# Spectral stage: the forward transform of a frequency in one piece of 256 columns, sharing two PSUM banks with the backward transform

## The chip, the cores and the metric

The kernel runs on one core of a Trainium2 chip (trn2). The metric is the device time of one execution in microseconds; the lower the better. The time before is the median of three runs.

## The reference

A small network of two "metaformer" layers on an image batch x[4, 128, 64, 64] (fp32). Layer 0 is a Mamba block (two selective scans over 4096 tokens) and a mixture of experts; layer 1 is a recurrent convolution that sweeps over the image in four directions, and a spectral filter. Only the last one matters here. Cut to its core:

```python
U_plus  = irfft(rfft(phi) * rfft(u))[:sl]          # each of 16 filters k, each channel d, n = 8192
U_minus = irfft(rfft(phi) * rfft(u * sgn))[:sl] * sgn
out = einsum('btkd,k,kde->bte', U_plus, sigma**0.25, Mpp) + einsum('btkd,k,kde->bte', U_minus, sigma**0.25, Mpm)
```

It is a causal long convolution: per frequency, the 128 channels of an image are multiplied by a complex 128 x 128 matrix that is a sum over filters.

## The kernel before, in words

The program is a sequence of stages that follow one another with all engines joined in between: load, layer norms, Mamba, projection, experts, sweep, the autoregressive part, the filters' and the signal's first transform, then `spectral_stage` (line 1636) and `inverse_stage` (line 1907). The change touches `spectral_stage` alone.

A sequence of 4096 is cut in 32 blocks of 128 (FREQS = 32). The stage's outer loop runs over i = 0..31, called a frequency here. Each holds 128 sub-frequencies in two halves (h = 0, 1) of 64. The work of one frequency:

- **Build.** For each half, 128 matmuls (96 x 128, bf16, 16 groups of 8, line 1808) make the complex matrices of the 64 sub-frequencies from `phi` and `m_stack`, in the PSUM buffer `g_bank` (4 banks, two groups of 8 at a time). ScalarE copies the even groups (line 1844), VectorE the odd ones (line 1827) to `g` in SBUF; the next build of that parity waits for the copy (`g_act`, `g_dve`).
- **Forward** (`forward`, lines 1783 and 1784). The signal `a` of the frequency times sine and cosine tables `fwd`: 8 fp32 matmuls per piece, which the profile shows as 16 instructions, since an fp32 matmul is two. Before, there are two pieces, p = 0 and 1, each with 128 columns (32 sub-frequencies of each half and part), in `x_bank` (one bank). Piece 0 stands in half 0 at pair 10, piece 1 in half 1 at pair 2. VectorE's `copy_x(i, p)` (lines 1854 and 1856) takes each piece to `x`, after the copy of g for c = 11 of half 0 and for c = 3 of half 1.
- **Apply** (line 1771). Each matrix g times its 16 columns of x, in `y_bank` (2 banks), 16 groups per half, one half late: while half 0 of frequency i is built, half 1 of frequency i-1 is applied, and while half 1 of i is built, half 0 of i is applied. So half 0 of the builds ends with the y of frequency i-1: ScalarE's `keep_y` (line 1836) stored the first part, VectorE's `add_y` (line 1864) adds the second, in four quarters j = 0..3 after the copies of c = 3, 7, 11 and 15.
- **Move y.** SP, the DMA queue that issues every transfer, works in a fixed order in each frequency: load `inv`; write y to DRAM in two halves of 4 transfers (line 1699; half k waits for `y_added`, two quarters each); wait for all of them to land (`wait_y`); load phi of the next frequency; load `y_t` in two transfers (line 1710), which transposes y through DRAM; load `a` and `fwd` of the next frequency (lines 1691 and 1692, waiting for `x_made`); store z; load the second phi.
- **Backward** (`backward`, lines 1794 and 1795). `y_t` times `inv`: two pieces (pair 0 and 1), each 4 fp32 matmuls of 256 columns (8 instructions), both in the same `z_bank` (one bank), in half 1 at pairs 8 and 12. Piece 0 waits for `inv_loaded` and `y_loaded`. VectorE's `copy_z` (line 1871) takes each to `z` after the copies of c = 9 and 13.

TensorE's order is written out by hand: for every pair of groups, 16 builds, then a forward or backward piece where one stands there, then two groups applied. A pair's builds therefore start every so many microseconds, and a frequency has 16 pairs. The order of VectorE and ScalarE is written out in the same way. After the loop the last half is applied, its y goes the same way through DRAM, and the last two backward pieces run.

```python
                        if pair == (2 if h else 10):
                            forward(i, h)
                        if h == 1 and pair in (8, 12):
                            backward(i, pair // 12)
```

Of the kernel before, what the change touches and what calls it, by code (L numbers as in the profile page):

```python
# [1635 lines left out]
def spectral_stage(nc, tag, w, m_stack, phi_dram, uhat_dram, y_dram, yhat_dram):  # L1636
# [5 lines left out]
    with ExitStack() as ctx:  # L1642
# [13 lines left out]
        x_bank = s.ps("x_bank", [C, IMG, 4, HALF // 2])  # L1656
        z_bank = s.ps("z_bank", [C, 2, 2, C])
# [22 lines left out]
        def _(sp):  # L1680
# [7 lines left out]
            def load_a(i, first=False):  # L1688
                if not first:
                    sp.wait_ge(x_made, 2 * i)  # L1690
                sp.dma_start(a[:], uhat_dram[bass.ds(2 * i, 2)].rearrange("r b t c -> t (r b) c")).then_inc(a_loaded, 16)
                sp.dma_start(fwd[:], w["forward"][bass.ds(i, 1)].rearrange("o t k n -> (o t) k n")).then_inc(a_loaded, 16)
# [61 lines left out]
        def _(pe):  # L1754
# [21 lines left out]
            def forward(i, p):  # L1776
                if p == 0:
                    pe.wait_ge(a_loaded, 32 * i + 32)
                pe.wait_ge(x_ready, 2 * i + (p + 1))
                cols = slice(HALF // 2 * p, HALF // 2 * (p + 1))  # L1780
                tables = fwd[:].rearrange("t k (h n) -> t (k h) n", h=2)[:, :, cols]
                for b in range(IMG):
                    nc.tensor.matmul(x_bank[:, b], a[:, b], tables[:, 2:6], start=True, stop=False)
                    mm = nc.tensor.matmul(x_bank[:, b], a[:, IMG + b], tables[:, 0:4], start=False, stop=True)
                mm.then_inc(x_made, 1)

            def backward(i, pair):

                if pair == 0:
                    pe.wait_ge(inv_loaded, 16 * i + 16)  # L1790
                    pe.wait_ge(y_loaded, 32 * i + 32)
                pe.wait_ge(z_copied, 2 * i + pair + 1)
                for b in range(2):
                    nc.tensor.matmul(z_bank[:, b], y_t[:, 2 * pair + b], inv[:, 1:3], start=True, stop=False)
                    mm = nc.tensor.matmul(z_bank[:, b], y_t[:, IMG + 2 * pair + b], inv[:, 0:2], start=False, stop=True)
                mm.then_inc(z_made, 1)

            pe.wait_ge(zeroed, 5)
            with nc.Fori(0, FREQS, engines=(mybir.EngineType.PE,), hint_back_edge=True) as i:
                for h in range(2):  # L1800
                    n = 2 * i + h
                    pe.wait_ge(phi_loaded[h], 16 * i + 16)
                    for pair in range(0, BUILDS, 2):
                        for c in range(pair, pair + 2):

                            pe.wait_ge(g_dve if c % 2 else g_act, G_HALF * n + c // 2 + 1)
                            for e in range(BUILD):
                                mm = nc.tensor.matmul(g_bank[:, c % 2, e], m_stack[:, h, BUILD * c + e], phi[:, h],  # L1808
                                                      start=True, stop=True)
                            mm.then_inc(built, 1)  # L1810
                        if pair == (2 if h else 10):
                            forward(i, h)
                        if h == 1 and pair in (8, 12):
                            backward(i, pair // 12)
                        for c in range(pair, pair + 2):
                            apply(i, 1 - h, c)
            for c in range(GROUPS):
                apply(FREQS, 1, c)
            for pair in range(2):
                backward(FREQS, pair)  # L1820
# [28 lines left out]
        def _(dve):  # L1849
            def copy_x(i, p):  # L1850
                dve.wait_ge(x_made, 2 * i + (p + 1))
# [3 lines left out]
                                      x_bank[:].rearrange("c b q f -> c f q b"))  # L1855
                nc.vector.tensor_scalar(x[:, rows, 0:2 * IMG].rearrange("c f (q b) -> c f q b", b=IMG),
                                        x_bank[:, :, 2:4].rearrange("c b q f -> c f q b"), -1.0, None,
# [9 lines left out]
            def copy_z(i, pair):  # L1867
                dve.wait_ge(z_made, 2 * i + pair + 3)
                if pair == 0:
                    dve.wait_ge(z_stored, 16 * i + 16)  # L1870
                nc.vector.tensor_copy(z[:, :, 2 * pair:2 * pair + 2].rearrange("e r b t -> e b r t"),
                                      z_bank[:]).then_inc(z_copied, 1)
# [8 lines left out]
            with dve.Fori(0, FREQS) as i:  # L1881
                for h in range(2):
                    n = 2 * i + h
                    for c in range(1, BUILDS, 2):
# [3 lines left out]
                        if c == (3 if h else 11):  # L1888
# [289 lines left out]
```

## Time and profile before

| | |
|---|---|
| median of 3 runs | 8412.28 us (8411.77 to 8419.22) |
| the profiled execution's own time | 8409.0 us |
| its span | 8407.2 us |
| granted TensorE clock, mean of the span | 0.934 |
| TensorE matmul busy | 6528.0 us (78% of the span) |
| TensorE weight load busy | 4246.6 us (51%) |
| VectorE busy | 5304.5 us (63%) |
| ScalarE busy | 4520.1 us (54%) |
| GpSimd busy | 3484.2 us (41%) |

The percentages are means over stages with different limits: Mamba takes more than half of the span, the spectral stage some 1.3 ms near its end, from about 6970 to 8285 us. Times in rows count from the start of the span. PE is TensorE's matmuls, PEld its weight loads, DVE VectorE, ACT ScalarE, POOL GpSimd, SPq the DMA queue of SyncE. A timeline row gives start, duration, engine, line, operation, what is written from what, the count merged, and in brackets the idle time before it with what ended it; "issue" there means that the profile shows nothing that was waited for.

### The profile page before, as it was taken

How to read it: one execution, taken by the hardware profiler on the slowest of the kernel's cores; microseconds unless marked ns; L12 is line 12 of the kernel's file. 1: busy time of each engine (PE TensorE's matmuls, PEld its weight loads, DVE VectorE, ACT ScalarE, POOL GpSimd, SP SyncE). 2: the span in 40 equal slices, each digit the busy share in tenths (PEclk: the TensorE clock that was granted, in tenths of full speed). 3: DMA queues.
4: the chain of work that ended last, by engine and by line, in shares of the span. 5: the costliest groups of instructions: out<-in, count | busy, mean ns of one | idle time of the engine just before them, and what ended most of it. 6: DMA issues, size and time to landing. Idle time of an engine off the chain costs nothing. (4 is left out here: it accounts for less than half of the span.)

```text
span 8407.2 us, 158285 instructions
## 1 busy us (share of the span) xinstructions
PE 6528.0 (78%) x54845; PEld 4246.6 (51%) x54862; DVE 5304.5 (63%) x6202; ACT 4520.1 (54%) x7719; POOL 3484.2 (41%) x2280
## 2 busy tenths in 40 slices
PE   5667677677667766667777689899998658999996
PEld 2333333333333333333333344599997326888883
DVE  4777777777777777777777668511113346666664
ACT  3777777777777777777777521233333133444441
POOL 1777777777777777777777500000000000000000
PEclk8999999998999999999999899999999889999998
DMA  1111111111111111111111100000000341222226
GB/s 61 38 38 38 38 38 38 38 38 36 35 36 34 38 38 38 38 38 38 38 38 38 66 5 0 12 0 0 0 0 0 116 167 54 62 67 63 62 62 187
DMA packets 295393, 373.39 MB, mean 44 GB/s; under 512 B 60592, under 2 KB 190000, under 8 KB 290864
## 3 DMA queue, kind: packets, MB, share of 16 engines
q1 hardware_dynamic: 294992, 368.56, 14.3%
q8 instruction: 189, 3.10, 0.1%
q14 instruction: 212, 1.74, 0.1%
HBM read 256.18 MB, written 112.20 MB: 44 GB/s over the span
## 5 line engine op out<-in xcount | busy, mean ns | idle before, releaser
L699 DVE TENSOR_TENSOR_SCAN mamba_h<-mamba_decay,mamba_carry,mamba_inject 128x512 f32<-128x512 f32 x2048 | 2513.6, 1263 | 711.8 <-PE mamba_inject L421 455.9
L802 POOL TENSOR_TENSOR mamba_h<-mamba_h,mamba_c_rep 128x1024 f32<-128x1024 f32 x1024 | 2473.7, 2416 | 80.2
L421 PE MATMUL mamba_inject<-sb_ident,mamba_prod 128*128 128x128 f32 x8200 | 1371.4, 298 | 993.5 <-DVE mamba_h L699 877.0
L421 PEld LDWEIGHTS mamba_inject<-sb_ident,mamba_prod 128*128 128x128 f32 x8200 | 1005.5, 151 | 1999.6 <-DVE mamba_h L699 1422.5
L595 ACT ACTIVATE mamba_decay<-mamba_dt_rep,sb_a_log 128x512 f32<-128x512 f32 x2052 | 1438.5, 713 | 805.9 <-DVE mamba_h L699 803.8
L1164 PE MATMUL sweep_bank<-sweep_run,sb_sweep 128*128 128x128 f32 x9000 | 1008.9, 274 | 16.2 <-DVE sweep_run L1181 16.2
L1164 PEld LDWEIGHTS sweep_bank<-sweep_run,sb_sweep 128*128 128x128 f32 x9000 | 1008.1, 191 | 17.1 <-DVE sweep_run L1181 17.1
L587 ACT ACTIVATE mamba_prod<-mamba_dtu_t,mamba_b_t 128x256 f32<-128x256 f32 x2056 | 966.6, 494 | 0.0
L794 POOL TENSOR_TENSOR mamba_carry<-mamba_h,mamba_zero 128x2 f32<-128x2 f32 x1024 | 477.3, 466 | 1042.3 <-DVE mamba_h L699 1037.2
L1844 ACT ACTIVATE spectral_g<-spectral_g_bank 128x1024 f32<-128x1024 f32 x512 | 524.3, 1024 | 604.2 <-PE spectral_g_bank L1808 604.2
L1827 DVE COPY spectral_g<-spectral_g_bank 128x1024 f32<-128x1024 f32 x512 | 626.5, 1224 | 347.7 <-PE spectral_g_bank L1808 336.8
L689 DVE TENSOR_TENSOR mamba_prod<-mamba_dtu_t,mamba_b_t 128x1024 f32<-128x1024 f32 x514 | 807.6, 1571 | 3.7 <-ACT mamba_dtu_t L577 3.7
L1188 DVE TENSOR_TENSOR sweep_run<-sweep_part,wide 128x128 f32<-128x128 f32 x500 | 168.6, 337 | 843.4 <-ACT sweep_part L1200 843.4
L1808 PE MATMUL spectral_g_bank<-spectral_phi,m_stack 96*128 96x128 bf16 x8192 | 553.7, 220 | 54.0 <-DMA spectral_phi<-phi_hat 38.9
L431 PE MATMUL mamba_y_bank<-mamba_h,sb_sum_sel 128*32 128x512 f32 x4104 | 566.6, 625 | 0.0
L1771 PE MATMUL spectral_y_bank<-spectral_g,spectral_x 128*16 128x128 f32 x16640 | 555.2, 274 | 0.8 <-issue 0.7
L1808 PEld LDWEIGHTS spectral_g_bank<-spectral_phi,m_stack 96*128 96x128 bf16 x8192 | 460.4, 98 | 168.6 <-issue 141.2
L368 PE MATMUL mamba_front<-mamba_x_in,sb_conv_w 128*128 128x512 f32 x1056 | 502.8, 599 | 34.5 <-ACT mamba_x_in L520 34.5
L1771 PEld LDWEIGHTS spectral_y_bank<-spectral_g,spectral_x 128*16 128x16 f32 x16640 | 409.7, 96 | 70.9 <-issue 23.1
L1203 ACT ACTIVATE wide<-sweep_run 128x128 f32 x500 | 183.2, 366 | 343.5 <-DVE sweep_run L1188 343.5
L1200 ACT ACTIVATE sweep_part<-sweep_bank,sb_sweep_b 128x128 f32<-128x128 f32 x500 | 183.9, 368 | 319.5 <-PE sweep_bank L1164 319.5
L403 PE MATMUL mamba_misc<-mamba_x_dbl,sb_spread_c 128*128 128x512 f32 x518 | 282.2, 627 | 8.0 <-ACT mamba_c_rep L570 7.3
(255 smaller groups left out, 7289.3 us busy)
## 6 DMA issues: line engine op xcount, KB each, us to landing
mamba_dt_rep<-dt_kept SPq DMA_DIRECT2D x2080, 64.0 KB, 1.9
dt_kept<-mamba_dt SPq DMA_DIRECT2D x65, 512.0 KB, 2.8
y_within<-spectral_y SPq DMA_DIRECT2D x264, 64.0 KB, 1.9
spectral_y_t<-y_within SPq DMA_DIRECT2D x66, 256.0 KB, 3.8
yhat<-spectral_z SPq DMA_DIRECT2D x33, 512.0 KB, 2.8
uhat<-forward_out SPq DMA_DIRECT2D x8, 2048.0 KB, 8.8
spectral_a<-uhat SPq DMA_DIRECT2D x32, 512.0 KB, 4.5
inverse_rows<-yhat SPq DMA_DIRECT2D x8, 2048.0 KB, 11.4
```

Of the source, the lines that this page charges most:

```text
L421: mm = nc.tensor.transpose(inject[:, n % 3, C * t:C * (t + 1)], prod[:, j % 2, t, k].rearrange("p n c -> p (n c)"), consts["ident"][:])
L431: mm = nc.tensor.matmul(y_bank[32 * k:32 * (k + 1), half], w["sum_sel"][:], h[:, PARTS * (b % 3) + k], start=(j == 0), stop=(j == QUADS - ...
L587: nc.scalar.activation(prod[:, j % 2, t, :, part], dtu_by_32[:, t], ACT.Identity, scale=b_t[:, q % 2, t, n:n + 1]).then_inc(prod_act, 1)
L595: nc.scalar.activation(decay[:, n % DECAYS], dt_rep[:, k], ACT.Exp, scale=neg_a[:, n:n + 1]).then_inc(decayed, 1)
L689: nc.vector.tensor_tensor(prod[:, j % 2, :, :, part], dtu_by_32, factor, ALU.mult).then_inc(prod_dve, 1)
L699: nc.vector.tensor_tensor_scan(h[:, PARTS * (b % 3) + k], decay[:, n % DECAYS], inject[:, n % 3], carry[:, v, n:n + 1], ALU.mult, ALU.add) ...
L802: nc.gpsimd.tensor_tensor(h[:, at:at + 2], h[:, at:at + 2], c_rep[:, j].unsqueeze(1).to_broadcast([C, 2, NT]), ALU.mult).then_inc(weighed, 1)
L1164: mm = nc.tensor.matmul(bank[:, g, 0:G * SIDE], w["sweep"][:, k, j], run[:, slot, g * G:(g + 1) * G, j:j + SIDE], start=(j == 0), stop=(j ...
L1771: mm = nc.tensor.matmul(y_bank[32 * tile:32 * tile + ROWS, c // 4 % 2, c % 4], x[:, f, first:first + ROWS], g[:, half, part, f], start=(pa ...
L1808: mm = nc.tensor.matmul(g_bank[:, c % 2, e], m_stack[:, h, BUILD * c + e], phi[:, h], start=True, stop=True)
L1827: copy(g[:, h, :, :, BUILD * c:BUILD * (c + 1)].rearrange("d r f e -> d (r f) e"), g_bank[:, c % 2].rearrange("d e r f -> d (r f) e")).the ...
L1844: copy_g(act, lambda out, src: nc.scalar.activation(out, src, ACT.Copy), n, h, c, g_act)
```

## The change

`x_bank` and `z_bank` become two views of one buffer of two banks. The forward transform is one piece per frequency with 256 columns, in half 0 at pair 12; it waits for the previous frequency's copies of z. `copy_x` still has two parts: after c = 13 of half 0 and after c = 1 of half 1. The two backward pieces write to different banks; piece 0 waits for the second `copy_x`, piece 1 for nothing more. `load_a` counts one `x_made` per frequency.

```diff
--- before.py
+++ after.py
@@ -1653,8 +1653,9 @@
         sign = s.sb("sign", [C, 1])
         g_bank = s.ps("g_bank", [C, 2, BUILD, 2, HALF])
         y_bank = s.ps("y_bank", [C, 2, 4, C])
-        x_bank = s.ps("x_bank", [C, IMG, 4, HALF // 2])
-        z_bank = s.ps("z_bank", [C, 2, 2, C])
+        xz_bank = s.ps("xz_bank", [C, IMG, 4, HALF])
+        x_bank = xz_bank[:]
+        z_bank = [xz_bank[:, 2 * pair:2 * pair + 2].rearrange("c b (r t) f -> c b r (t f)", r=2) for pair in range(2)]
         phi_loaded = [s.sem(f"phi_loaded{h}") for h in range(2)]
         a_loaded = s.sem("a_loaded")
         inv_loaded = s.sem("inv_loaded")
@@ -1687,7 +1688,7 @@
 
             def load_a(i, first=False):
                 if not first:
-                    sp.wait_ge(x_made, 2 * i)
+                    sp.wait_ge(x_made, i)
                 sp.dma_start(a[:], uhat_dram[bass.ds(2 * i, 2)].rearrange("r b t c -> t (r b) c")).then_inc(a_loaded, 16)
                 sp.dma_start(fwd[:], w["forward"][bass.ds(i, 1)].rearrange("o t k n -> (o t) k n")).then_inc(a_loaded, 16)
 
@@ -1773,26 +1774,28 @@
                                               start=(part == 0), stop=(part == 1), skip_group_check=True)
                 mm.then_inc(applied, 1)
 
-            def forward(i, p):
-                if p == 0:
-                    pe.wait_ge(a_loaded, 32 * i + 32)
-                pe.wait_ge(x_ready, 2 * i + (p + 1))
-                cols = slice(HALF // 2 * p, HALF // 2 * (p + 1))
-                tables = fwd[:].rearrange("t k (h n) -> t (k h) n", h=2)[:, :, cols]
+            def forward(i):
+                pe.wait_ge(a_loaded, 32 * i + 32)
+                pe.wait_ge(z_copied, 2 * i + 1)
+                flat = fwd[:].rearrange("t k n -> t (k n)")
                 for b in range(IMG):
-                    nc.tensor.matmul(x_bank[:, b], a[:, b], tables[:, 2:6], start=True, stop=False)
-                    mm = nc.tensor.matmul(x_bank[:, b], a[:, IMG + b], tables[:, 0:4], start=False, stop=True)
+                    dst = x_bank[:, b].rearrange("c q f -> c (q f)")
+                    nc.tensor.matmul(dst, a[:, b], flat[:, C:3 * C], start=True, stop=False)
+                    mm = nc.tensor.matmul(dst, a[:, IMG + b], flat[:, 0:2 * C], start=False, stop=True)
                 mm.then_inc(x_made, 1)
 
-            def backward(i, pair):
+            def backward(i, pair, last=False):
 
                 if pair == 0:
                     pe.wait_ge(inv_loaded, 16 * i + 16)
                     pe.wait_ge(y_loaded, 32 * i + 32)
-                pe.wait_ge(z_copied, 2 * i + pair + 1)
+                if pair == 0 and last:
+                    pe.wait_ge(z_copied, 2 * i + 1)
+                elif pair == 0:
+                    pe.wait_ge(x_ready, 2 * i + 3)
                 for b in range(2):
-                    nc.tensor.matmul(z_bank[:, b], y_t[:, 2 * pair + b], inv[:, 1:3], start=True, stop=False)
-                    mm = nc.tensor.matmul(z_bank[:, b], y_t[:, IMG + 2 * pair + b], inv[:, 0:2], start=False, stop=True)
+                    nc.tensor.matmul(z_bank[pair][:, b], y_t[:, 2 * pair + b], inv[:, 1:3], start=True, stop=False)
+                    mm = nc.tensor.matmul(z_bank[pair][:, b], y_t[:, IMG + 2 * pair + b], inv[:, 0:2], start=False, stop=True)
                 mm.then_inc(z_made, 1)
 
             pe.wait_ge(zeroed, 5)
@@ -1808,8 +1811,8 @@
                                 mm = nc.tensor.matmul(g_bank[:, c % 2, e], m_stack[:, h, BUILD * c + e], phi[:, h],
                                                       start=True, stop=True)
                             mm.then_inc(built, 1)
-                        if pair == (2 if h else 10):
-                            forward(i, h)
+                        if h == 0 and pair == 12:
+                            forward(i)
                         if h == 1 and pair in (8, 12):
                             backward(i, pair // 12)
                         for c in range(pair, pair + 2):
@@ -1817,7 +1820,7 @@
             for c in range(GROUPS):
                 apply(FREQS, 1, c)
             for pair in range(2):
-                backward(FREQS, pair)
+                backward(FREQS, pair, last=True)
 
         def copy_g(eng, copy, n, h, c, ready):
 
@@ -1848,13 +1851,14 @@
         @block.vector
         def _(dve):
             def copy_x(i, p):
-                dve.wait_ge(x_made, 2 * i + (p + 1))
+                if p == 0:
+                    dve.wait_ge(x_made, i + 1)
                 dve.wait_ge(applied, 2 * GROUPS * i + (8 * p + 24))
                 rows = slice(HALF // 2 * p, HALF // 2 * (p + 1))
                 nc.vector.tensor_copy(x[:, rows, 2 * IMG:].rearrange("c f (q b) -> c f q b", b=IMG),
-                                      x_bank[:].rearrange("c b q f -> c f q b"))
+                                      x_bank[:, :, :, rows].rearrange("c b q f -> c f q b"))
                 nc.vector.tensor_scalar(x[:, rows, 0:2 * IMG].rearrange("c f (q b) -> c f q b", b=IMG),
-                                        x_bank[:, :, 2:4].rearrange("c b q f -> c f q b"), -1.0, None,
+                                        x_bank[:, :, 2:4, rows].rearrange("c b q f -> c f q b"), -1.0, None,
                                         ALU.mult).then_inc(x_ready, 1)
 
             def add_y(i, j):
@@ -1869,7 +1873,7 @@
                 if pair == 0:
                     dve.wait_ge(z_stored, 16 * i + 16)
                 nc.vector.tensor_copy(z[:, :, 2 * pair:2 * pair + 2].rearrange("e r b t -> e b r t"),
-                                      z_bank[:]).then_inc(z_copied, 1)
+                                      z_bank[pair]).then_inc(z_copied, 1)
 
             for buffer in (g[:, 1], x[:], y_t[:], y[:], y_bank[:]):
                 nc.vector.memset(buffer, 0.0).then_inc(zeroed, 1)
@@ -1885,7 +1889,7 @@
                         copy_g(dve, nc.vector.tensor_copy, n, h, c, g_dve)
                         if h == 0 and c % 4 == 3:
                             add_y(i, c // 4)
-                        if c == (3 if h else 11):
+                        if c == (1 if h else 13):
                             copy_x(i, h)
                         if h == 1 and c in (9, 13):
                             copy_z(i, c // 13)
```

## Rows read from the trace of the kernel before

**Rows 1.** Windows: us; busy (count) of PE, PEld, DVE, ACT, POOL; clock, DMA.
```profile
7497.60:7537.44 39.84, 39.37 (x820) 33.36 (x821) 25.55 (x26) 18.45 (x21) 0.00 (x0) 1.00 0.23 64
7336.22:7377.35 41.13, 39.55 (x820) 33.40 (x821) 25.55 (x26) 18.45 (x21) 0.00 (x0) 1.00 0.22 62
7016.23:8217.60 1201.37, 1183.33 (x24484) 1001.12 (x24485) 766.69 (x780) 553.47 (x601) 0.00 (x0) 1.00 0.23 63
```

**Rows 2.** Waits, spectral stage: total us, times, longest.
```profile
PEld spectral_g_bank L1808 <- DVE spectral_g L1827: 20.6, 32, 0.6
...
PEld spectral_z_bank L1794 <- issue: 16.1, 13, 9.3
```

**Rows 3.** Timeline, PE builds before a plain pair and around a forward piece.
```profile
7504.48 1.07 PE L1808 MATMUL spectral_g_bank<-spectral_phi,m_stack 96*128 96x128 bf16 x16
...
7506.48 1.07 PE L1808 MATMUL spectral_g_bank<-spectral_phi,m_stack 96*128 96x128 bf16 x16
...
7510.32 1.07 PE L1808 MATMUL spectral_g_bank<-spectral_phi,m_stack 96*128 96x128 bf16 x16
```

**Rows 4.** Timeline, DVE after the first forward piece, and the late builds.
```profile
7510.54 0.75 DVE L1864 SCALAR_TENSOR_TENSOR spectral_y<-spectral_y_bank,spectral_sign,spectral_y 128x512 f32<-128x512 f32 x1 [1.73 <-PE spectral_y_bank L1771]
...
7511.21 0.68 DVE L1854 COPY spectral_x<-spectral_x_bank 128x512 f32<-128x512 f32 x1
...
7512.14 1.21 DVE L1827 COPY spectral_g<-spectral_g_bank 128x1024 f32<-128x1024 f32 x1
...
7514.96 1.07 PE L1808 MATMUL spectral_g_bank<-spectral_phi,m_stack 96*128 96x128 bf16 x16
```

**Rows 5.** Timeline, PE around the first backward piece.
```profile
7524.78 1.07 PE L1808 MATMUL spectral_g_bank<-spectral_phi,m_stack 96*128 96x128 bf16 x16
...
7525.64 0.30 PEld L1794 LDWEIGHTS spectral_z_bank<-spectral_inv,spectral_y_t 128*128 128x128 f32 x2
...
7528.56 1.07 PE L1808 MATMUL spectral_g_bank<-spectral_phi,m_stack 96*128 96x128 bf16 x16
```

**Rows 6.** Timeline, from add_y(3) to the loads of y_t.
```profile
7515.21 0.74 DVE L1864 SCALAR_TENSOR_TENSOR spectral_y<-spectral_y_bank,spectral_sign,spectral_y 128x512 f32<-128x512 f32 x1
...
7516.14 1.92 SPq L1699 DMA_DIRECT2D y_within<-spectral_y  x4
...
7520.47 1.32 SPq L1710 DMA_DIRECT2D spectral_y_t<-y_within  x2
```

**Rows 7.** Timeline, backward piece of frequency 9.
```profile
7365.55 0.30 PEld L1794 LDWEIGHTS spectral_z_bank<-spectral_inv,spectral_y_t 128*128 128x128 f32 x2 [1.25 <-issue]
```

**Rows 8.** y_t loads: second of frequency 1, of frequency 30, all 66.
```profile
L1710 SPq DMA_DIRECT2D spectral_y_t<-y_within x1: 537/537/537, 7039.9 to 7039.9; - x1
...
DMA to landing us min/median/max: 4.8/4.8/4.8
...
L1710 SPq DMA_DIRECT2D spectral_y_t<-y_within x1: 537/537/537, 8201.4 to 8201.4; - x1
...
DMA to landing us min/median/max: 3.9/3.9/3.9
...
DMA to landing us min/median/max: 3.5/3.8/5.6
```

**Rows 9.** Timeline and window, mamba stage, PE after idle time.
```profile
192.87 1.13 PE L379 MATMUL mamba_front<-mamba_x_in,sb_in 128*128 128x512 f32 x2 [2.37 <-ACT mamba_u L531]
...
335.06 2.08 PE L379 MATMUL mamba_front<-mamba_x_in,sb_in 128*128 128x512 f32 x2 [2.43 <-ACT mamba_u L531]
...
335.00:338.40 3.40, 3.34 (x7) 1.92 (x8) 1.69 (x3) 2.28 (x5) 3.32 (x3) 0.50 0.01 2
```

**Rows 10.** The last frequency: y_t loads; the last backward piece.
```profile
L1710 SPq DMA_DIRECT2D spectral_y_t<-y_within x2: 575/589/603, 8239.5 to 8240.1; - x2
...
DMA to landing us min/median/max: 3.6/3.7/3.8
...
8278.47 0.70 PE L1794 MATMUL spectral_z_bank<-spectral_inv,spectral_y_t 128*128 128x256 f32 x2 [0.78 <-DVE spectral_z L1871]
```

## The prediction

> **What bounds the kernel now.** I read the windows of the spectral stage first, because the change touches nothing else. From the first VectorE copy of frequency 1 (counted from 0) to that of frequency 31, TensorE is busy 1183 of 1201 us at the full granted clock, VectorE 767, ScalarE 553 [rows 1]. So TensorE sets the pace: 1201.37 / 30 = 40.05 us per frequency. Single frequencies differ, though: one takes 39.84 us and another 41.13 [rows 1]. Something that is not arithmetic ends a few waits. The waits tell what [rows 2]: TensorE stalls for VectorE's copy of the built matrices once in each of the 32 frequencies (20.6 us of weight-load idle), and at least 13 times it idles before a backward piece until "issue", a release that the view does not name (9.3 us of these are at the stage's end). The code leaves only transfers for it: `backward(i, 0)` waits for `inv` and for `y_t`.
>
> The timeline of one frequency then gives every step; positions below count from its first VectorE copy, at 7497.60, the start of its window.
> A plain pair (16 builds, then two groups applied) takes 2.00 us; with a piece of the forward transform inside, 3.84. So one piece of 16 instructions on 128 columns costs **1.84 us** [rows 3].
> The first piece makes a stall as well. It delays the apply for which VectorE's `add_y(2)` waits (1.73 us idle), `copy_x` follows for 0.93 us (7511.21 to 7512.14), and only then comes the copy for c=13, on which the build of c=15 stands. The two pairs from 7510.32 to 7514.96 take 4.64 us in place of 4.00: **0.64 us** of stall [rows 3, 4].
> A backward piece, 8 instructions on 256 columns, makes a pair last 3.78 us: **1.78 us** [rows 5].
>
> **The hidden chain.** `add_y(3)` ends at 7515.95 (18.35 from the start). SP then writes the y rows, waits for their landing, loads phi, and issues the two `y_t` loads from 7520.47, 4.52 us after that end [rows 6]. The second starts 0.80 us behind the first, within their 1.32. TensorE arrived by itself at 7525.64, with no idle time in the row, 9.69 us after the add [rows 5], so here the data were there, just. In frequency 9 it had to wait (idle 1.25 us) [rows 7], and that frequency is the one of 41.13 us: 41.13 - 39.84 = 1.29, so a late `y_t` lengthens the period one for one. The second load's time to landing is 4.8 us in frequency 1 (issued 7039.9) and 3.9 us in frequency 30 (8201.4), the longest of all 5.6 [rows 8]. Over these 30 frequencies it lands 9.1 to 10.9 us after the add's end, **9.67 in the mean** (4.52 + 0.80 + 4.35). In 14 of them that was later than TensorE came.
>
> **The change part by part.**
> - *Forward in one piece.* Out go two pieces, 2 x 1.84 = 3.68 us. In comes one with 16 instructions on 256 columns, the form that a backward piece has 8 of. Twice 1.78 is 3.56; of that, 0.06 is the entry and exit of a piece, paid once: **3.50 us**. Lower bound 3.45 (no entry), upper 3.68 (no saving). So halving the number of weight loads saves only 0.18 us a frequency. The row says why: 8 instructions on 256 columns take 0.22 us each, 16 on 128 take 0.115 [rows 3, 5], so time goes with the columns, and the weight loads are hidden.
>  The Trainium skill ("TensorE: Matmul & The Clock Gate", Back-to-back issue gap) would have it otherwise: in a sustained stream it gives 81 ns per matmul at 128 columns and 131 ns at 512, so that wider matmuls cost little more. By that, laid on a straight line and scaled to 0.115 us, 256 columns would cost some 0.14 us (an estimate), the forward 2.2 us, and the sum would end near 8397. This trace disagrees, with 0.22 us [rows 5].
> - *Where it stands.* All of it now lies in h=0, at pair 12. Before `add_y(3)` that adds 3.50 - 1.84 = 1.66 us. Behind it, in h=1 pair 2, 1.84 us disappear.
> - *The stall at c=15.* `add_y(2)` no longer meets a forward piece. `copy_x(i, 0)` comes after the copy of c=13 and waits for `x_made`; behind it on VectorE stand the copy of c=15, whose builds end 2.0 us after the forward (an apply and a build, half a pair each), and `add_y(3)`. It needs 0.93 us in that gap. The stall of 0.64 us goes. What is late next: in h=1 `copy_x(i, 1)` pushes the copy of c=3; that ends some 4.4 us after the half's first build, and the build of c=5 asks for it at 4.5. Were it late, the 1.9 us wait below covers it; so nothing. The price of reading two banks is not in the trace; even doubled (+0.93 us) it fits both covers.
> - *h=0 in sum:* +1.66 - 0.64 = **+1.02 us**, so `add_y(3)` ends at 19.37.
> - *The wait for y_t.* No step of SP's chain between `add_y(3)` and `y_t` is touched: the same writes, phi, loads, and behind them the same loads of a and fwd, whose wait on `x_made` has long been met. TensorE now arrives 9.69 - 1.84 = 7.85 us after the add, and the data 9.67 + 0.06 after it. So it waits **1.88 us** in the mean, from 1.3 to 3.1. Queued behind the wait: the backward piece, the applies of pair 8 and all later builds; ScalarE's `keep_y(2)` and VectorE's `copy_z` wait for these.
> - *After it nothing changes:* from the backward start (7525.64) to the next frequency's first copy (7537.44) 11.80 us.
> - *Shared banks.* Backward's new wait on `x_ready` is met some 10 us earlier, and `forward`'s on `z_copied` since the frequency before. Pair 1 no longer waits for the copy of pair 0, which was done anyway, except at the very end: there 0.78 us of TensorE idle goes, about -1.0 with what lies around it [rows 10].
>
> **The sum.** New period: 18.35 + 1.02 + 9.67 + 0.06 + 11.80 = 40.90 us, against 40.05: +0.85. Times 30 frequencies: +25.5. Frequency 0 adds the same kind of shift, +1.0. In the last frequency no a, fwd or phi is loaded, and the second `y_t` load, issued at 8240.1, lands after at most 3.8 us: 8.0 us after the add (8217.60 + 18.35) [rows 1, 10]. TensorE waits 0.25 us and the frequency shrinks by 0.6. The end gives 1.0. In all 25.5 + 1.0 - 0.6 - 1.0 = +24.9. The profiled execution took 8409.0 us, which makes 8433.9; it lies 3.3 below the median of 8412.28, to which I add the same: **8437 us, +0.3%**. TensorE does gain 0.18 + 0.64 us a frequency, but the path up to `add_y(3)` grows by 1.02 us, and the 1.84 us taken out behind it lie in front of a wait.
>
> **Rivals.**
> 1. *Faster: y_t does not bind.* If the transfer landed before TensorE came, the period would be 39.84 - 0.18 - 0.64 = 39.02, so 31 x 1.03 = 32 us less: 8380. For it speaks only TensorE's 98% busy share; against it rows 5 to 8: the earliest of 30 landings, 9.1 us, is still 1.25 us later than 7.85. Chance 0.05.
> 2. *Faster: width is cheap in the forward.* If a matmul on 256 columns cost what one on 128 does, 0.115 us, the piece would take 1.84 us and not 3.50. The add, and with it the whole chain behind, would come 1.66 us earlier: 31 x 1.66 = 51 us, 8386. Against it stand the 0.22 us of the same form in rows 5. The Trainium skill's rule of above leans this way. Chance 0.02.
> 3. *No change that can be measured* (a measurement of this kernel can tell about 0.2%, 17 us). If every landing were as early as the earliest, 9.1, the period would be 40.33, +0.28, and the whole +8: 8420. 13 of the 30 landings lie within 0.35 us of the earliest, and a mean 0.3 us lower would do to reach the bound (-9 us, 8428). Against it: nothing in the chain or beside it is changed. Chance 0.09.
> 4. *Slower still: the clock falls in the new wait.* TensorE idles 1.9 us once a frequency. In the mamba stage an idle of 2.37 us left the next two L379 matmuls at 1.13 us; after one of 2.43 us the granted clock was 0.50 (1.2 GHz) and they took 2.08 [rows 9]. The Trainium skill (same page, Part 1: The HAM clock gate) agrees that idleness lowers the clock to 1.2 GHz. If each frequency lost those 0.95 us and as much again behind them, that is 31 x 1.9 = 59 us: 8496. Few waits will pass 2.4 us, the point from which it decides. Chance 0.05.
> 5. *The stall does not go but moves*, because VectorE is late elsewhere in h=0: up to +0.64 us a frequency, 20 us, 8457. Chance 0.04.
>
> **Numbers.** Forecast 0.75, its own range 8428 to 8448 (forward 3.45 to 3.68: -2 to +6; mean landing 0.2 us either way: 6). Its lower edge touches the 0.2% line at 8429; I count 0.02 of it there. Faster: rivals 1 and 2, 0.07. Same: rival 3 and the edge, 0.11. Slower: 0.73 + 0.05 + 0.04 = 0.82. The range takes in rival 3 down to its earliest landings and rival 5: 8419 to 8456.
>
> **What would show it.** In the profile after: no TensorE wait for VectorE's copy at L1808's counterpart; 16 forward matmuls a frequency of 0.22 us each; "issue" (or a `y_t` transfer) ahead of the first backward matmul in all of some 32 frequencies, 1.9 us each, about 58 us in all; half 1 beginning 19.5 us after half 0; SP's order and the 4.52 us unchanged; periods near 40.9. I am wrong if that wait is absent, if `y_t` is issued sooner than 4.5 us after the add, or if the clock leaves 1.00.

## The result and the profile after

The changed kernel takes 8463.98 us (median of 4 runs, 8462.47 to 8465.14) against 8412.03 (4 runs, 8410.21 to 8419.22): **52 us slower**, ratio 1.006, 95% interval [1.0043, 1.0077]. The forecast was 8437, range 8419 to 8456. The direction held; the size foretold (+25) was half of what came, and the result lies outside the range. The profiled execution took 8465.14 us and its span is 8463.3, which is 56.1 us more than the span before: the one profiled execution of each kernel lies 3.3 us below and 1.2 above its median. Stages that the change does not touch differ by some us from run to run as well (the table below), so a few us of a total are not explained here.

Lines have moved by up to four: the builds are now L1811, apply L1772, forward L1783 and L1784, backward L1797 and L1798, and both write `spectral_xz_bank`. Windows of the profile after (columns as in rows 1): frequencies 1 to 30, frequency 13 and frequency 15.

```profile
7023.07:8267.05 1243.98, 1187.78 (x24004) 985.98 (x24003) 763.78 (x781) 553.13 (x601) 0.00 (x0) 0.99 0.22 61
7521.18:7565.68 44.50, 42.16 (x804) 34.44 (x805) 25.46 (x27) 18.44 (x21) 0.00 (x0) 0.92 0.21 57
7606.27:7646.80 40.53, 39.23 (x804) 32.66 (x803) 25.46 (x27) 18.44 (x21) 0.00 (x0) 1.00 0.22 63
```

1243.98 us for 30 frequencies is 41.47 each, against 40.05 [rows 1]. Frequency 15 takes 40.53, close to what was foretold. Frequency 13 takes 44.50, and its column of the granted clock says 0.92: this was foretold for none. The waits of the stage (total us, times, longest), to set beside rows 2:

```profile
PEld spectral_xz_bank L1797 <- issue: 74.1, 33, 9.3
...
PE spectral_xz_bank L1797 <- DMA spectral_y_t<-y_within: 59.4, 32, 3.0
```

TensorE waits for `y_t` in each of the 32 frequencies, 59.4 us in all, 1.86 us each, counted from the end of its last matmul. Its weight loads, which run ahead of the matmuls, stand idle longer: 74.1 us less the 9.3 at the stage's end, 2.03 us each. The stall of L1808 for VectorE's copy is gone from the list. The timeline shows the forward piece, `add_y(3)` and the `y_t` loads of frequency 14:

```profile
7576.55 1.07 PE L1811 MATMUL spectral_g_bank<-spectral_phi,m_stack 96*128 96x128 bf16 x16
...
7582.06 1.07 PE L1811 MATMUL spectral_g_bank<-spectral_phi,m_stack 96*128 96x128 bf16 x16
...
7584.31 0.74 DVE L1868 SCALAR_TENSOR_TENSOR spectral_y<-spectral_y_bank,spectral_sign,spectral_y 128x512 f32<-128x512 f32 x1
...
7589.58 1.33 SPq L1711 DMA_DIRECT2D spectral_y_t<-y_within  x2
```

The pair with the forward takes 5.51 us where a plain one takes 2.00: 3.51 us for the piece (3.50 foretold). `add_y(3)` ends at 7585.05, 19.37 us after the first copy (7565.68), and `y_t` is issued 4.53 us behind it, as in rows 6.

What was not foretold stands in frequency 13, behind its wait:

```profile
7550.96 1.22 PE L1797 MATMUL spectral_xz_bank<-spectral_inv,spectral_y_t 128*128 128x256 f32 x2 [2.34 <-DMA spectral_y_t<-y_within]
...
7554.66 1.91 PE L1772 MATMUL spectral_y_bank<-spectral_g,spectral_x 128*16 128x128 f32 x32
...
7556.51 1.36 PE L1811 MATMUL spectral_g_bank<-spectral_phi,m_stack 96*128 96x128 bf16 x16
...
7557.80 1.07 PE L1772 MATMUL spectral_y_bank<-spectral_g,spectral_x 128*16 128x128 f32 x32
```

After 2.34 us of idle time the backward piece, the apply and the next builds run at half speed: the 32 apply instructions take 1.91 us in place of 1.07. From the backward's start to the next frequency's first copy this costs 14.73 us, not 11.80. Seven of 32 frequencies (0, 5, 7, 9, 13, 17, 19) have such a stretch at a granted clock of 0.50 behind the wait.

**Where the 56.1 us between the two spans went**, read from the starts of the first copies and the rows between:

| stretch | measured | foretold |
|---|---|---|
| up to the stage's first copy (not touched) | +3.3 | 0 |
| frequency 0 | +3.5 (2.8 of it low clock) | +1.0 |
| frequencies 1 to 30 | +42.6 | +25.5 |
| frequency 31 and the last half applied, to the `y_t` load | +5.0 | -0.6 |
| the last two backward pieces | -1.1 | -1.0 |
| inverse stage (not touched) | +2.7 | 0 |

In frequencies 1 to 30, per frequency: the add comes 1.02 us later, as foretold. The second `y_t` load lands 9.70 us after it (9.67 foretold). TensorE starts 0.24 us after the landing (0.06 foretold). The rest takes 12.16 us in the mean (11.80 foretold), all of that excess in the six frequencies of these 30 at the low clock (10.8 us in sum).

### The profile page after: what moved, and what is told of

It reads as the page before. It is cut to its first block and busy times, and to the rows that moved or that the text cites. A ratio compares the mean times of both kernels' runs of the same rounds, so it can differ in the third digit from the quotient of the medians.

```text
span 8463.3 us, 157183 instructions
## 1 busy us (share of the span) xinstructions
PE 6530.3 (77%) x54350; PEld 4225.3 (50%) x54350; DVE 5272.9 (62%) x6202; ACT 4512.5 (53%) x7719; POOL 3480.5 (41%) x2280
## 5 line engine op out<-in xcount | busy, mean ns | idle before, releaser
L689 DVE TENSOR_TENSOR mamba_prod<-mamba_dtu_t,mamba_b_t 128x1024 f32<-128x1024 f32 x514 | 771.7, 1501 | 3.7 <-ACT mamba_dtu_t L577 3.7
L1811 PE MATMUL spectral_g_bank<-spectral_phi,m_stack 96*128 96x128 bf16 x8192 | 549.2, 220 | 39.1 <-DMA spectral_phi<-phi_hat 39.1
L1772 PE MATMUL spectral_y_bank<-spectral_g,spectral_x 128*16 128x128 f32 x16640 | 562.0, 277 | 3.7 <-issue 3.7
L1811 PEld LDWEIGHTS spectral_g_bank<-spectral_phi,m_stack 96*128 96x128 bf16 x8192 | 461.3, 98 | 149.2 <-issue 142.4
L1772 PEld LDWEIGHTS spectral_y_bank<-spectral_g,spectral_x 128*16 128x16 f32 x16640 | 413.9, 97 | 83.7 <-issue 38.4
```

Source lines behind the costliest of these rows:

```text
L689: nc.vector.tensor_tensor(prod[:, j % 2, :, :, part], dtu_by_32, factor, ALU.mult).then_inc(prod_dve, 1)
L1772: mm = nc.tensor.matmul(y_bank[32 * tile:32 * tile + ROWS, c // 4 % 2, c % 4], x[:, f, first:first + ROWS], g[:, half, part, f], start=(pa ...
```

## The experiments

The **theory** after this reading: the wait for `y_t` is the whole cause. It costs its own length, it lets the clock fall where it is long, and something between the landing and the first matmul lengthens it (the added wait for `x_ready`, with the register instruction that works out its value). Against it: that the one wide piece or the shared banks cost time themselves.

### Take TensorE's arrival away from y_t

```diff
-                        if h == 1 and pair in (8, 12):
-                            backward(i, pair // 12)
+                        if h == 1 and pair in (12, 14):
+                            backward(i, pair // 14)
...
-                        if h == 1 and c in (9, 13):
-                            copy_z(i, c // 13)
+                        if h == 1 and c in (13, 15):
+                            copy_z(i, c // 15)
```

> The changed kernel with the backward pieces at pairs 12 and 14 of half 1 (copies of z after c = 13 and 15) in place of 8 and 12. Theory (the y_t transfer, 9.7 us after add_y(3), is what the changed kernel waits for, and its clock falls only because of that wait): TensorE arrives 4.0 us later, 11.8 us after the add, and never waits; granted clock 1.00 in all 30 inner frequencies; period 39.02 us (39.84 - 0.18 - 0.64), total 8412 - 32 = 8380, within 8374 to 8390. Rival (the one piece or the shared banks themselves cost time, the wait is only where it shows): the period stays above 40.5 and the total near 8445 to 8465. Rival (y_t slides behind TensorE again): waits remain, period near 40.

8385.07 us, inside the range (ratio 0.9968 [0.9955, 0.998] to the kernel before, measured beside it, as every ratio below). The changed kernel was not run again beside the experiments; the kernel before, which was, came to 8411 to 8414 us each time against the 8412 beside the changed kernel. Window of frequencies 1 to 30, and the only wait of a backward piece in the stage, the one at its end:

```profile
7016.18:8187.08 1170.90, 1170.90 (x24004) 978.87 (x24005) 764.23 (x781) 553.54 (x601) 0.00 (x0) 1.00 0.24 65
...
PE spectral_xz_bank L1797 <- issue: 9.2, 1, 9.2
```

39.03 us a frequency (39.02 foretold), TensorE busy in all 1170.90 us, clock 1.00. The wide piece and the shared banks are as cheap as priced: all that the change lost in these frequencies, it lost in front of `y_t` and in the low clock behind that wait. The loss at the loop's end stays (below).

### Keep the wait, fill it

```diff
                 if pair == 0:
+                    if last:
+                        pe.wait_ge(z_copied, 2 * i + 1)
+                    else:
+                        pe.wait_ge(x_ready, 2 * i + 3)
                     pe.wait_ge(inv_loaded, 16 * i + 16)
+                    if not last:
+                        for k in range(4):
+                            nc.tensor.matmul(z_bank[1][:, k % 2], inv[:, 0], inv[:, 1:3], start=True, stop=True)
                     pe.wait_ge(y_loaded, 32 * i + 32)
-                if pair == 0 and last:
-                    pe.wait_ge(z_copied, 2 * i + 1)
-                elif pair == 0:
-                    pe.wait_ge(x_ready, 2 * i + 3)
```

> The changed kernel with four added matmuls of 256 columns (8 instructions, 1.72 us of TensorE work on inv, result never read) ahead of the wait for y_t, after the waits for x_ready and inv. Theory (the clock falls because TensorE stands idle for 2 us and more): the added work costs nothing, idle per frequency falls from 1.9 to about 0.3 us, no inner frequency is granted less than 1.00, the stretch behind the wait is 11.80 us in all; 10.6 us less in frequencies 1 to 30, 2.8 in frequency 0, and 5 us more since the register instruction now stands ahead of the wait: 8464 - 18 = 8446, within 8440 to 8452. Rival (the low clock comes from something else, or the extra time is noise): the added work is hidden or not, the clock still falls in 6 of 30, total 8458 to 8466, or 8464 + 55 if it is not hidden.

8442.5 us (1.0038 [1.0024, 1.0052]), inside the range and 21 us less than the changed kernel, for more work:

```profile
7016.80:8246.36 1229.56, 1226.15 (x24244) 1023.15 (x24246) 764.21 (x781) 553.51 (x601) 0.00 (x0) 1.00 0.22 62
...
PE spectral_xz_bank L1800 <- DMA spectral_y_t<-y_within: 4.9, 8, 1.7
```

The clock stays at 1.00 in all 30 frequencies. The period falls from 41.47 to 40.99 us though `y_t` lands when it did (9.65 us after the add): 14 us over 30 frequencies. Of these 9 lie behind the backward's start (the low clock, less about 1.5 for added matmuls that run past the landing in half of the frequencies), and 4 in the shorter way from the landing to the first weight load. Frequency 0 gives 2 more, and the loop's end 5, for a reason found below. Idle time, not the banks or the instruction mix, lets the clock fall. Not all of the 21 us belongs to the added work, though, because the run also changes the order of the waits. Against the next run, which has that order and no added work, it is 10 us faster: 3.0 in frequencies 1 to 30, 2.5 in frequency 0, and most of the rest at the loop's end and in stages not touched. So the useless matmuls themselves are worth some 5 us.

### The order of the waits

In the changed kernel the wait for `x_ready`, and with it the register instruction that works out its value, is written behind the waits for `inv` and `y_t`; in the kernel of this run it stands ahead of them. The profile counts no register instruction, so the run tests the order and not that instruction alone.

```diff
                 if pair == 0:
+                    if last:
+                        pe.wait_ge(z_copied, 2 * i + 1)
+                    else:
+                        pe.wait_ge(x_ready, 2 * i + 3)
                     pe.wait_ge(inv_loaded, 16 * i + 16)
                     pe.wait_ge(y_loaded, 32 * i + 32)
-                if pair == 0 and last:
-                    pe.wait_ge(z_copied, 2 * i + 1)
-                elif pair == 0:
-                    pe.wait_ge(x_ready, 2 * i + 3)
```

> The changed kernel with the waits of the first backward piece in another order: x_ready, inv, and y_loaded last. In the changed kernel the register instruction that works out the value for x_ready stands behind the wait for y_t. Theory (this instruction is the 0.16 us by which the backward starts later after the landing than before, 0.22 to 0.27 in place of 0.06): landing to first weight load 0.06 us again, about 5 us less: 8459; the clock drops stay, so the total may lie from 8453 to 8465. Rival (the 0.16 us are the semaphore's or the bank's): still 0.22, total unchanged at 8464.

8452.49 us (1.0048 [1.0031, 1.0065]), 11.5 less than the changed kernel and just below the range. From landing to the first weight load it is now 0.11 us in the mean, not 0.24: 4 us over 30 frequencies. Another 4 us are low clock (four of the 30 frequencies, not six) and 3 us earlier landings. So the order of the waits is worth 0.13 us a frequency, and the rest of the gain came by the clock and by chance. Whether the register instruction or the additional wait itself takes the time was not separated, and 0.05 us against the kernel before stays unexplained. The waits for `y_t` themselves stay:

```profile
PE spectral_xz_bank L1797 <- DMA spectral_y_t<-y_within: 53.3, 32, 3.4
```

### The stall at c = 15 alone

The kernel before, with `pair == (2 if h else 12)` for the forward pieces and `c == (3 if h else 13)` for the copies to x; banks and pieces as they were.

> The kernel before with only its first forward piece moved from pair 10 to pair 12 of half 0, and its copy to x from c = 11 to c = 13; two pieces, banks of their own. Theory (the stall of 0.64 us at c = 15 comes from the forward piece standing ahead of add_y(2), and everything behind add_y(3) keeps its margin): half 0 takes 17.8 us in place of 18.46, y_t lands 9.67 us after the add as before, period 40.05 - 0.64 = 39.41, total 8412 - 20 = 8392, within 8388 to 8396. Rival (the stall moves to another place): period unchanged at 40.0, 8412.

8394.26 us (0.9978 [0.9968, 0.9987]), inside the range. Half 0 takes 17.81 us in place of 18.46, and frequencies 1 to 30:

```profile
7020.45:8203.30 1182.85, 1178.84 (x24484) 1001.20 (x24486) 769.86 (x781) 553.52 (x601) 0.00 (x0) 1.00 0.23 64
```

39.43 us each (39.41 foretold). So the stall was 0.65 us, and without it these frequencies take 18.5 us less and the whole 17 us less; removing it needs neither the wide piece nor the shared banks, and with half 1 as long as before, TensorE still reaches `y_t` 9.7 us after the add.

### Shorten the chain instead

```diff
-                if not last:
-                    load_phi(i + 1, 2 * i + 2, 0)
                 load_y(i)
                 if not last:
+                    load_phi(i + 1, 2 * i + 2, 0)
                     load_a(i + 1)
```

> The changed kernel with SP's order altered in one place: the next frequency's phi is loaded behind y_t and no longer ahead of it. No instruction of TensorE, VectorE or ScalarE changes. Theory (SP's chain from add_y(3) to the landing of y_t sets the period of the changed kernel): y_t is issued 0.44 us earlier (4.1 us after the add in place of 4.54), the period falls by as much, 31 x 0.44 = 14 us, and since fewer waits reach 2 us, up to 8 us less are lost at the low clock: 8464 - 14 to 22 = 8442 to 8450. Rival (TensorE's own work or its banks set the period): unchanged, 8460 to 8466.

8422.82 us (1.0011 [1.0002, 1.0021]): 41 us less than the changed kernel, where 14 to 22 were expected, and 19 below the range. Window, wait and the landing times of all `y_t` loads (compare rows 8 for the last):

```profile
7025.62:8229.97 1204.35, 1177.09 (x24004) 979.98 (x24006) 764.23 (x781) 553.87 (x601) 0.00 (x0) 1.00 0.23 63
...
PE spectral_xz_bank L1796 <- DMA spectral_y_t<-y_within: 30.2, 32, 2.6
...
DMA to landing us min/median/max: 3.5/3.8/4.5
```

The direction is that of the theory and the size is not. `y_t` is issued 3.93 us after the add, 0.62 earlier and not 0.44: with phi its wait on `built` also left the front, which by the code is the only other step taken out of the chain. The landing came 0.97 earlier, so 0.35 more than the issue, and its longest time fell from 5.6 to 4.5 us. With a wait of 0.94 us in the mean (30.2 / 32), no inner frequency saw the low clock. Over 30 frequencies the earlier landing is 29 us and the low clock 11, which is the whole of the gain: the theory had the cause right and put the landing at half of what it gave. The next run asks what the 0.35 us are.

### Whose company slows y_t

```diff
                 load_y(i)
-                if not last:
-                    load_a(i + 1)
                 store_z(i)
                 if not last:
+                    load_a(i + 1)
                     load_phi(i + 1, 2 * i + 3, 1)
```

> The changed kernel with the loads of the next a and fwd (704 KB) moved on SP from right behind the y_t loads to behind the store of z; phi stays where it is, so y_t is issued 4.54 us after the add as before. Theory (the y_t loads take 3.6 to 5.6 us because the a and fwd loads share the queues with them; with phi behind, these came 0.5 us later and the landing was earlier by 0.35 us more than the issue): second y_t lands 9.0 to 9.2 us after the add in place of 9.70, with less spread; period 40.5 at 1.00 clock, hardly a frequency at a lower clock, total 8464 - 31 x 0.6 - 11 = 8434, within 8425 to 8442. Rival (the spread of y_t's landing is its own or the memory's): landing 9.7, total 8460 to 8466.

8441.46 us (1.0032 [1.0019, 1.0045]), inside the range. Window, landing times, and the backward piece of frequency 22:

```profile
7022.37:8242.16 1219.79, 1178.72 (x24004) 980.88 (x24005) 764.12 (x780) 553.10 (x601) 0.00 (x0) 1.00 0.23 62
...
DMA to landing us min/median/max: 3.5/3.8/4.6
...
7903.94 0.97 PE L1796 MATMUL spectral_xz_bank<-spectral_inv,spectral_y_t 128*128 128x256 f32 x2 [1.52 <-DMA spectral_y_t<-y_within]
...
7904.70 1.06 PE L1797 MATMUL spectral_xz_bank<-spectral_inv,spectral_y_t 128*128 128x256 f32 x2
...
7904.30:7907.60 3.30, 3.30 (x14) 2.16 (x16) 0.00 (x0) 0.00 (x0) 0.00 (x0) 0.50 0.00 0
```

Issued as late as ever (4.55 us after the add), the second load now lands at 9.20 us and never takes more than 4.6. So the a and fwd loads right behind it made it 0.5 us slower in the mean, and the spread of 9.1 to 10.9 us that the prediction took as given was mostly theirs: it is 9.0 to 9.4 here. The load's own time, from issue to landing, is 4.37 us in the changed kernel, 4.00 with phi between it and them (the run before), and 3.86 here.

The mean clock of the window reads 1.00, but one of the 30 frequencies still lost the clock: in frequency 22 TensorE was idle for 1.52 us, the next matmuls ran at a granted clock of 0.50, and the frequency took 42.38 us in place of some 40.6. Three waits of 1.53 to 1.55 us passed without a fall in the same run.

### The form of the forward alone

In place of the wide matmuls the loop over p = 0 and 1 of the kernel before (128 columns, 32 instructions), all at pair 12 of half 0, in the same banks.

> The changed kernel with its forward transform written as before, 32 instructions of 128 columns, but all of it at pair 12 of half 0, in the same two banks. Theory (the place of the forward costs the time, its form gives back little): half 0 lasts 0.13 us longer than the changed kernel's 19.48 (32 x 0.1115 + 0.06 = 3.63 against 3.50), the waits for y_t stay at 1.3 to 3.1 us, total 8464 + 4 = 8468, within 8460 to 8476 as the clock falls in more or fewer frequencies. Rival (256 columns are what costs): half 0 gets shorter and the total falls clearly below 8455.

8458.16 us (1.005 [1.0034, 1.0067]). Half 0 lasts 19.60 us, 0.12 more than with the wide form (0.13 foretold), and the frequencies

```profile
7021.55:8268.64 1247.09, 1188.51 (x24484) 1004.66 (x24483) 764.23 (x780) 553.89 (x601) 0.00 (x0) 0.99 0.22 61
```

are 41.57 us long, 0.10 more than in the changed kernel. The total is 6 us below that kernel, though, and 2 below the range. In the two traces this is 5.2 us less at the loop's end, where this kernel has no stall (see the end of the loop), 2.6 less in frequency 0, and 4.1 less in the inverse stage that nothing touched, against 3.1 more in frequencies 1 to 30. The form is worth 0.12 us, the place cost the time.

> The kernel before with its first forward piece at pair 12 of half 0, and the backward pieces at pairs 12 and 14 of half 1; two forward pieces of 128 columns, banks of their own. Against the run with late backward pieces it differs in the one forward piece alone. Theory (with y_t out of the way, one piece of 256 columns gains 0.18 us a frequency and nothing else): no wait for y_t, period 39.84 - 0.64 = 39.20, total 8412 - 26 = 8386 less the loop's exit stall if it has none (3 us), so 8383 to 8388. Rival (one piece and its shared banks are worth more, since a wait of the backward's second piece is gone too): 8392 or more.

The same question with `y_t` out of the way: the two-piece kernel of above with late backward pieces, without the shared banks. 8385.56 us (0.9966 [0.9952, 0.998]), inside the range.

```profile
7020.01:8195.81 1175.80, 1175.80 (x24484) 1000.57 (x24485) 769.73 (x780) 553.21 (x601) 0.00 (x0) 1.00 0.24 65
```

39.19 us a frequency against 39.03: the wide piece gains 0.16 us, 5 us in all. In total the two are level, because the kernel with the wide piece pays some 4 us at the loop's end.

### The end of the loop

In the changed kernel TensorE stood idle 6 matmul instructions after the loop ended, with nothing to wait for that the profile shows, and restarted at the low clock:

```profile
8305.95 0.41 PE L1772 MATMUL spectral_y_bank<-spectral_g,spectral_x 128*16 128x128 f32 x6 [0.37 <-issue]
8309.71 9.67 PE L1772 MATMUL spectral_y_bank<-spectral_g,spectral_x 128*16 128x128 f32 x250 [3.36 <-issue]
```

The kernel before has no idle time of more than 0.36 us there. With late backward pieces it was:

```profile
8228.09 8.81 PE L1772 MATMUL spectral_y_bank<-spectral_g,spectral_x 128*16 128x128 f32 x250 [2.81 <-issue]
```

To that kernel, 8 small matmuls were added ahead of the loop, which only shift the code behind them.

```diff
             pe.wait_ge(zeroed, 5)
+            pe.wait_ge(phi_loaded[0], 16)
+            for k in range(8):
+                nc.tensor.matmul(z_bank[1][:, k % 2, 0], m_stack[:, 0, k], phi[:, 0], start=True, stop=True)
```

> The kernel with the late backward pieces and 8 small matmuls (16 instructions, result never read) on TensorE ahead of its loop, which shift the code of the loop and of what follows. Both the changed kernel and that one stand idle for 2.8 to 3.4 us once, some 16 instructions after the loop ends, where the kernel before has 0.3. Theory (it hangs on where the code behind the loop lies): the idle time goes or moves; total 3 to 5 us below the 8385 of the kernel with late backward pieces: 8380 to 8382. Rival (it hangs on how far TensorE's work is ahead of its instruction stream at the loop's end): idle 2.8 us again, total 8385 to 8386.

8379.19 us (0.9958 [0.9944, 0.9972]), 0.8 below the range, the fastest kernel of the study and 34 us below the one before.

```profile
8230.17 0.39 PE L1772 MATMUL spectral_y_bank<-spectral_g,spectral_x 128*16 128x128 f32 x2 [0.35 <-issue]
```

The longest idle time there is 0.35 us again, and from the last build to the last `y_t` load it takes 15.94 us in place of 19.76. It was 0.37 and 0.35 in the runs with filled waits and with narrow pieces, and 3.2 to 3.6 in three others whose TensorE program is as long as the changed one's (wait order, phi behind, a behind z). So it hangs on where the code lies; how was not tried.

### The kernel before, with phi behind y_t

> The kernel before with phi loaded behind y_t, nothing else. Theory (14 of its 30 inner frequencies wait for y_t, 0.2 us in the mean, and TensorE's own work is 39.84 us): no wait is left, period 39.84, total 8412 - 31 x 0.21 = 8405, within 8402 to 8409. Rival (y_t binds the kernel before as it binds the changed one): 0.6 to 1.0 us a frequency less, 8380 to 8393.

8406.29 us (0.9992 [0.9983, 1.0001]), 7 us below the kernel before as measured beside it, inside the range, though the interval just reaches no change.

```profile
7019.14:8214.39 1195.25, 1181.00 (x24484) 1000.64 (x24483) 766.89 (x781) 553.11 (x601) 0.00 (x0) 1.00 0.23 64
```

39.84 us a frequency: the kernel before was bound by TensorE with a margin of nearly nothing to `y_t`, as the prediction had it.

## Why the prediction was right in its direction and wrong in its size

- *The hidden chain, and the wait of 1.88 us:* right in its mechanism. That the profile's 1.86 us agrees so closely is luck: it counts from the end of the matmuls, while the text counted from where the backward's weight load would have started. In that measure the wait is 2.08 us, longer by the term of 0.06 us below. The late backward pieces (39.03 us a frequency) and phi behind `y_t` show from both sides that the wait set the period.
- *The forward at 3.50 us, width no bargain:* right (3.51). The Trainium skill's matmul spacing ("TensorE: Matmul & The Clock Gate", Back-to-back issue gap) would have made it cheaper; the piece of 16 on 256 columns costs 0.22 us each, as rows 5 said.
- *The stall of 0.64 us goes and nothing takes its place:* right. Half 0 is 19.48 us, and the kernel with the stall alone removed gained 17 us.
- *The clock in the new wait, rival 4:* **the step that failed.** The prediction put "Few waits will pass 2.4 us, the point from which it decides" at a chance of 0.05, and made it all or nothing: no fall in the forecast, one in each frequency in the rival. In the changed kernel the clock fell after none of the 21 waits for `y_t` that left TensorE idle for less than 1.95 us, and after 7 of the 11 longer ones in the loop, from 1.98 us up. Four of these seven waits are shorter than the 2.4 us from which the text let the clock decide, and with another order of transfers a wait of 1.52 us was enough. Each fall cost 1.5 to 2.9 us, near the 0.95 us and as much again of the text. The sum lacked 13.6 us: 10.8 in frequencies 1 to 30, 2.8 in frequency 0. The text's own range of waits, 1.3 to 3.1 us, with a mamba row of 2.37 us unharmed and one of 2.43 harmed, called for a share of them.
- *The data plus 0.06 us:* off by 0.18 us, 5.4 in 30 frequencies. 0.06 was read from a kernel without a wait for `x_ready` at this place; the diff writes that wait, with its register instruction, behind the one for `y_t`, and the run with another order of waits gave 0.13 of the 0.18 us back. The change adds a wait, and the text asked what stands behind TensorE but not what stands between the wait and the matmul.
- *Frequency 31 and the loop's end:* foretold -0.6, came +5.0. Up to its last build the frequency is 0.3 us shorter; the 5.3 us behind that are the stall after the loop and the low clock behind it, which the sum did not have and no row of before shows.
- *Landing 9.67 us, nothing in the chain changed:* right (9.70). Its spread came mostly from the loads of a and fwd right behind it. The last frequency, which has neither these nor phi, hinted at that and was used for itself alone [rows 10].

13.6 + 5.4 + 5.6 = 24.6 us, with the 24.9 foretold 49.5 of the stage's 50.0 (3.5 + 42.6 + 5.0 - 1.1 in the table); most of the rest is the landing, 0.03 us later in each of 30 frequencies.

## What to carry to other kernels

A transfer that lands just in time is a second bound with no row of its own: before work ahead of its wait is taken away, measure from the last thing that it waits for to its landing, and move the consumer back by as much. Where that chain binds, work moved from behind its start to before it lengthens the period by its whole length, though the engine has no more to do and stands idle for as long. Where waits of TensorE's come near a length after which a trace shows the clock falling, price a share of them, each fall with its cost, and not a yes or no from a single length.

## What the runs showed of the hardware that was not expected

- No single length of idle time decided whether TensorE's clock fell from 1.00 to 0.50. In the changed kernel, idle once in some 41 us, it never fell after up to 1.90 us idle and fell in 7 of 11 cases between 1.98 and 3.04; 2.07, 2.26, 2.83 and 2.92 us passed without a fall. Taken over the five kernels in which TensorE waits for `y_t` in every frequency (the changed one, another wait order, phi behind, a behind z, narrow pieces), it fell in none of the waits below 1.5 us, in 4 of 36 from 1.5 to 1.95 (1.52, 1.82, 1.86 and 1.87), in 9 of 23 from 1.95 to 2.5, and in 8 of 12 longer ones. With eight instructions of useless work in the gap it never fell in the inner frequencies, where at most 0.97 us of idle time was left.
- A 256 KB load issued 0.7 us ahead of 704 KB of others lands up to 5.6 us after its issue; with those moved away, within 4.6.
- After a loop of TensorE's, 2.8 to 3.6 us of idle time come or go with 16 or 32 instructions (weight loads counted) more or less in the loop or ahead of it.
